# VectorE reads eight tile numbers a group and keeps those of the group in front, in both attentions of a four-layer graph network

### What does this kernel compute?

```python
# layer 0: q, k, v are projections of h; 8 heads of 32
scores = einsum('ehd,ehd->eh', q[src], k[dst]) / sqrt(32)
m = segment_max(scores, dst)
e = exp(scores - m[dst])
z = segment_sum(e, dst)
out0 = segment_sum(v[src] * (e / max(z[dst], 1e-16)), dst)
# layers 1 and 2: sums of gathered rows over the edges, then gates or weights
...
# layer 3: xh = x @ W
e = leaky_relu(a_src[src] + a_dst[dst], 0.2)
m = segment_max(e, dst)
e = exp(e - m[dst])
out3 = segment_sum(xh[src] * (e / segment_sum(e, dst)[dst]), dst) + bias
# then a normalisation over the nodes, and out3 + x
```

### What was edited?

VectorE now reads exactly the eight numbers of its own group, from a multiple of eight on. The numbers of the put-off slots are not read again: they are taken from the registers that the group in front was read into, which stay in use for longer. Nothing else differs; the operations on tensors and their order are the same in both attentions.

```diff
+        held = []
+
         def tiles_for(j, h, back):
 
-            loaded = slot_tiles(DVE, slot(j, h) - back, GROUP + back)
-            return {s: loaded[back + s] for s in range(-back, GROUP)}
+            loaded = slot_tiles(DVE, slot(j, h), GROUP)
+            tiles = {s: loaded[s] for s in range(GROUP)}
+            if back:
+                tiles.update({s - GROUP: held[-1][s] for s in range(GROUP - back, GROUP)})
+            held.append(loaded)
+            return tiles
```

### Where does the old version spend its time?

How to read it: one execution, slowest core, us unless ns; L and a number is a source line. 1 busy time by engine, 2 the same in 40 slices (tenths; PEclk the granted TensorE clock), 3 DMA queues, 4 the chain that set the end, 5 groups by cost and what they waited for, 6 DMA issues and landing times. The chain is left out here.

```text
span 9963.1 us, 100761 instructions
## 1 busy us (share of the span) xinstructions
PE 6454.3 (65%) x24815; PEld 3690.5 (37%) x24815; DVE 5756.4 (58%) x13622; ACT 1468.8 (15%) x4845; POOL 4464.2 (45%) x4557
## 2 busy tenths in 40 slices
PE   1677777776266666778876668766666466666652
PEld 1244444444133333444443224333333244434331
DVE  8778888888756643433333332233334766666666
ACT  0122222222000000000001112100000133333330
POOL 0024444444177766666662110266664044444430
PEclk9987778778588888898897679988887577777775
DMA  0454545545333333433333223333333233333332
GB/s 6 124 166 137 141 138 140 140 137 140 104 90 90 90 90 91 112 116 116 116 116 87 85 103 128 118 91 92 91 92 84 77 87 86 86 86 86 87 74 74
DMA packets 460468, 1025.08 MB, mean 103 GB/s; under 512 B 99948, under 2 KB 227865, under 8 KB 453330
## 3 DMA queue, kind: packets, MB, share of 16 engines
q0 software_dynamic: 240960, 702.53, 26.3%
q1 hardware_dynamic: 219026, 316.97, 9.7%
HBM read 852.09 MB, written 166.83 MB: 102 GB/s over the span
## 5 line engine op out<-in xcount | busy, mean ns | idle before, releaser
L691 PE MATMUL psum<-rows,oh 128*128 128x257 f32 (+2 forms) x8800 | 3190.5, 466 | 1626.8 <-issue 1020.7
L691 PEld LDWEIGHTS psum<-rows,oh 128*128 128x128 f32 x8800 | 1717.9, 223 | 2926.2 <-issue 2710.3
L698 DVE TENSOR_TENSOR acc<-acc,psum 128x264 f32 (+2 forms) x3520 | 1490.4, 423 | 1560.7 <-PE psum L691 967.5
L670 POOL DMA_INDIRECT rows<-qv_tab,src_i x880 | 843.1, 958 | 1622.3 <-PE psum L691 849.1
L670 POOL DMA_INDIRECT rows<-xh_tab,src_i x880 | 833.1, 947 | 1183.7 <-PE psum L691 620.5
L670 POOL DMA_INDIRECT rows<-hw_tab,rel_i x880 | 871.3, 990 | 908.9 <-SPq L2267 510.4
L787 PE MATMUL psum<-ident,ones 128*128 128x512 bf16 x3069 | 1262.2, 442 | 0.0
L670 POOL DMA_INDIRECT rows<-h_tab,src_i x880 | 912.9, 1037 | 446.9 <-issue 192.1
L670 POOL DMA_INDIRECT rows<-h_tab,wts x880 | 868.1, 987 | 420.2 <-issue 182.5
L698 DVE TENSOR_TENSOR kh<-kh,psum 128x257 f32 x880 | 371.6, 422 | 764.9 <-PE psum L691 463.5
L540 PE MATMUL psum<-wts,rows 128*128 128x512 f32 (+1 forms) x1600 | 670.8, 561 | 28.7 <-ACT rows L535 28.7
(11 more groups left out here) (316 smaller groups left out, 7170.9 us busy)
## 6 DMA issues: line engine op xcount, KB each, us to landing
wts<-hots SPq DMA_DIRECT2D x220, 256.0 KB
hw_tab<-kh SPq DMA_DIRECT2D x50, 1024.0 KB, 3.9
part_tab<-rows SPq DMA_DIRECT2D x50, 512.0 KB
rows<-part_tab SPq DMA_DIRECT2D x50, 512.0 KB, 3.8
x_tab<-rows SPq DMA_DIRECT2D x150, 128.0 KB, 1.8
hots<-oh SPq DMA_DIRECT2D x74, 256.0 KB, 2.7
rows<-x_tab SPq DMA_DIRECT2D x148, 128.0 KB, 3.0
rows<-qv_tab,src_i POOLq DMA_INDIRECT x880
```

The costliest lines, as they stand in the source:

```text
L670: nc.gpsimd.indirect_dma_start(rows[:, b, 0:width], None, table, bass.IndirectOffsetOnAxis(index, 0)).then_inc(ring[b], 16)
L691: nc.tensor.matmul(psum[:, banks[b % len(banks)], 0:width], oh[:, b // GROUP, b % GROUP], rows[:, b, at:at + width], start=True, stop=True ...
L698: nc.vector.tensor_tensor(to, to, psum[:, banks[b % len(banks)], 0:width], ALU.add).then_inc(acc_done, 1)
```

### How fast was the old version?

| what | value |
|---|---|
| time, median of 3 runs | 9973.68 us (9967.4 to 9973.74) |
| profiled execution | 9964.91 us, span 9963.1 us |
| busy over the span: PE, DVE, ACT, POOL | 65%, 58%, 15%, 45% |
| first attention, 623 to 2520 us of the span (1897 us): PE, DVE, ACT, POOL busy | 1334.97, 1526.83, 424.56, 827.91 us |
| second attention, 7930 to 9675 us (1745 us): PE, DVE, ACT, POOL busy | 1055.69, 1179.25, 623.79, 833.05 us |
| granted TensorE clock in these two stretches | 0.80, 0.76 |

### Did it help?

New time over old: 1.0018, so close to no change.

The changed kernel takes 9994.63 us (median of 27 runs, 9983.34 to 10008.27), the kernel before 9974.35 us in the same comparison (27 runs, 9966.76 to 9991.91). The ratio is 1.0018, with a 95% interval of 1.0012 to 1.0024: slower by about 20 us, where 9820 us was forecast.

A forecast was written before the change was run, and what follows sets the result against it. The first attention was taken as bound by VectorE, with its read of nine tile numbers on the path. The sum was 9973.7 - 148 (first attention) - 5 (second), about 9820 us, range 9785 to 9865 us.

The forecast's parts named there:

- The price of the read: VectorE's read: nine misaligned numbers cost about 0.19 us each; an aligned eight leaves a 0.2 to 0.5 us pause.
- The read on the critical path: First attention: the 1.71 us pause ahead of L1074 is the read, on the path; removal saves 130 to 165 us.
- the forecast saving of 148 us in the first attention: Likeliest saving from 1.2 to 1.5 us less pause in each of the 109 groups that read nine.
- TensorE should follow: First attention: TensorE idles 2.50 us ahead of L863, so should keep up; a little may be lost to its own read.
- The second attention: The 0.50 us pause ends half the time with TensorE's L857, larger TensorE waits follow; shorter read brings 0 to 15 us.
- The other side: Read costs by register count: nine to eight saves only 21 us, which could be taken back; kernel stays about 9965 us.

The follow-up runs named there:

- the two pairs of runs made for it: Kernel before, last three gathers started beside L863 or 2.3 us ahead, each at full width and 8 columns: 1.0006 and 1.0003; 1.0002 and 1.0001.

### Why was the prediction wrong?

L863 stands here for the eight TensorE matmuls that place a group's maxima, L857 for TensorE's turned maxima in front of them, L1074 for VectorE's first operation behind the read of the tile numbers, L1088 for VectorE's operation that takes L863's result, and L1055 for VectorE's product with the next group's keys. A report is the step of the semaphore by which an engine tells the others that its instruction is done.

**The main cause.** The change did what it was meant to do, and late reports of TensorE took it back. The read of the tile numbers fell from 2.065 to 0.597 us, and VectorE's wait behind it in the first attention from 177.8 to 28.5 us. But L863 then ran 1.3 us behind L857 in place of 2.8, and so closer to the last of the eight gathers that GpSimd starts 1.25 us apart: 0.60 us behind it in the median, 1.93 before. L863's report didn't move along with it. It still reached VectorE about 2.5 us behind the start of that last gather (2.74 us before the change), so that L1088 started 1.94 us behind L863's start in the median, 0.81 before. L1088's waits grew from 49 to 153 us, those for the next group's key products (L1055) from 8 to 104 us. Together with small ones this is a little more than the read had saved, and the first attention took 1903.6 us in place of 1885.2.

**How that is shown.** With GpSimd's last three gathers of a group held until L863 had reported, and nothing else altered, L1088 started 0.61 us behind L863 in every group, both new waits went, and the changed kernel took 0.9843 of the kernel before in place of 1.0018. With the same three gathers held for only about 1 us, so that they still surrounded L863, it took 0.9840. A gather near the matmuls is therefore harmless by itself, and so is TensorE's tighter order. On the kernel before, too, three gathers placed around L863 behind a pause left the report at 0.61 us and the time at 1.0002. What in the stream matters isn't separated: in both runs with gathers around L863, the stream was broken by a pause and the last gather started 0.3 to 0.5 us behind L863's start.

**The price of the read: right in its size, half right in its reason.** It was read as a pause by address rather than by number of registers, with 0.2 to 0.5 us left. L1074's pause became 0.24 us. The durations of the reads are 0.597 us for eight numbers from a multiple of eight, 0.849 us for twelve from a multiple of four, 1.098 us for sixteen from a multiple of sixteen, and 2.065 us for nine from one below a multiple of eight. So among the first three each number more costs 0.063 us, and only the nine fall out, at 0.23 us each. Whether that is their odd first address or their number, which is no multiple of four, no run tells. The Trainium skill, page "Runtime: NRT & Kernel Launch", section "Instruction fetch mechanics", states about 200 ns a register for such load instructions even in bulk, on a page that speaks of loads from HBM, where these read SBUF. The nine come near that (2.065 / 9 = 0.23 us each), the eight, twelve and sixteen don't (0.07 us each), and the measurement decides.

**The read on the critical path: right, in the sense of what it is worth when reports are prompt.** With the last gathers held and TensorE's pauses filled, the kernel before took 9905.29 us and the changed kernel 9768.89 us on the same chip: 136 us, against the forecast saving of 148 us in the first attention.

**"TensorE should follow": the step that failed.** The forecast took L863's 2.50 us of idle time as slack and let L863, and with it VectorE's next operation, start earlier by what the read became shorter. L863 did start earlier, and its records kept their length, 0.57 us; what grew was the time from there to the report, by 1.1 us in the median. The forecast moved L863 without asking what else ran at its new time, and put nothing down for it. Two signs stood in the trace of the kernel before. In the first attention L1088 started 0.81 us behind L863, 2.5 to 2.8 us behind the last gather, where 0.61 us is enough when the gathers stand elsewhere. In the second attention L1088 waited 165 us for "remote", most often starting 2.0 to 2.3 us behind L863's end, and L863 stands within GpSimd's stream there.

**The clock: not the cause.** The granted clock fell from 0.79 to 0.75 in the first attention, and a first look suggests that this is the loss. With the gathers held it was 0.82, and raising it further to 0.98 by filling TensorE's pauses left the time where it was (9774.85 and 9768.89 us). Without the hold, the filling raised it to 0.87, and the kernel took 1.0104 of the time before, since the added matmuls moved most of the late reports to L857, for which VectorE then waited 187 us.

**The second attention: right.** It took 1715.0 and 1715.3 us; L1074's wait there fell from 54 to 27 us and the waits for TensorE took that up.

**The other side.** The way to the other side that was named, a price by the number of registers, wasn't what happened. The chance of slower had been put at 0.01, which was far too sure for a change that moves a whole chain against another engine's fixed rhythm.

**What stays open.** Why TensorE's report is late behind GpSimd's gathers isn't shown. It isn't the matmuls that follow L863, which are the same in the groups with a prompt report; it isn't rows on their way alone, which arrived all through L863 in a run where the report was prompt. Whether it takes an unbroken stream or only a last gather that starts ahead of L863 stays open too, and the trace of the changed kernel points both ways: in three groups whose last gather started 0.01 to 0.62 us behind L863's start the report was prompt, but so it was in 14 whose last gather started ahead, behind a step of 1.5 us or more in the stream; and in the second attention reports were late although gathers started behind L863. Whether bytes or gather instructions do it couldn't be told, since in the two pairs of runs made for it nothing was late at full width.

### What carries over to other kernels?

When a pause is removed from one engine's chain, look at what the other engines do at the time to which the released work moves, and at whether the same handover is already late somewhere else in the trace under such company ("remote" with the producer long done). Measure the wait from the other engine's events as well as from the producer's: a consumer that keeps its distance to a gather, and not to the matmuls that it waits for, won't move with them. If it may be so, shift the other engine's work by a wait in the same edit: here holding the last three of eight gathers by about 1 us turned a loss of 0.2% into a gain of 1.6%. Read tables into registers in counts that are a multiple of four, from a multiple of four on: these reads took 0.07 us a number, the nine from an odd address 0.23 us.

### What did the runs show of the hardware?

- A read into VectorE's registers took 0.597 us for eight numbers from a multiple of eight, 0.849 us for twelve from a multiple of four, 1.098 us for sixteen from a multiple of sixteen, and 2.065 us for nine from one below a multiple of eight. Whether the first address or the count makes the nine slow isn't separated.
- The report of a TensorE instruction can reach two other engines 1 to 3 us behind its end while or just after GpSimd issues a stream of gathers 1.25 us apart. For L863 it arrived about 2.5 us behind the start of the stream's last gather; with matmuls added behind them it was seen for L837 (2.6 us behind its end) and L857 (3.2 us). Holding the last three gathers, by as little as about 1 us, removed it for L863.
- Added matmuls that keep TensorE's granted clock up made the kernel slower by 1% where their neighbours' reports became late, and neither faster nor slower by a measurable amount where reports were prompt.
